# A mixer that modulates at the evictions of transposed tiles, with eight decay pairs in flight and two banks for the summed states

## What was changed

The output projection now makes the transposed result (`oT`), which ScalarE scales by a column per channel as it evicts it; TensorE transposes it back, and VectorE adds it to x straight from PSUM. The second normalisation is transposed before it is modulated; ScalarE scales and shifts it at that eviction, and TensorE transposes the modulated tile back for the copy in DRAM, which ScalarE evicts. GpSimd loses its three passes over a 128x1024 tile for each batch, and the broadcast load of the modulation rows goes. The ring of decay pairs has eight places and ScalarE's lead is seven. The summed states alternate between two banks, and the other jobs share two instead of three. At each step TensorE sums before it makes scan inputs. The jobs of every engine have new steps (not all shown), and the moments of batches 1 to 7 are taken before the first batch's step sizes.

```diff
-DA_RING = 4
+DA_RING = 8
 H_RING = 4
-ACT_LEAD = 3
+ACT_LEAD = 7
...
+        oT = xn1[:, :, :].rearrange("p a n -> p (a n)").rearrange("p (k t) -> p k t", k=KD)
+        h2 = xn2
...
-        y_ps = psum[:, 4, :]
+        y_ps = psum[:, 4:6, :]
...
-            return psum[:, 5 + place[(name, i)] % 3, :]
+            return psum[:, 6 + place[(name, i)] % 2, :]
...
-            def load_mod_b(p):
-                if later(p):
-                    sp.wait_ge(h2_ready, p)
-                sp.dma_start(mod_b[:, :, :], mod_dram[bass.ds(p, 1), 2 * D:5 * D].rearrange("a (k n) -> (a k) n", k=3)
-                             .partition_broadcast(P)).then_inc(mod_b_loaded, 16)
...
+            def set_now2(p):
+                if later(p):
+                    pool.wait_ge(h2T_copied, KD * p)
+                pool.tensor_copy(now2[:, :], mods2[:, bass.ds(p, 1), :].rearrange("p a n -> p (a n)")).then_inc(now2_ready, 1)
...
-            def residual(p):
-                pool.wait_ge(o_scaled, 2 * (p + 1))
-                xs = x_all[:, bass.ds(TT * p, TT), :]
-                pool.tensor_tensor(xs, xs, xn2[:, :, :], ALU.add).then_inc(x1_ready, 1)
-            def norm2_scale(p):
-                pool.wait_ge(xn2_ready, p + 1)
-                pool.tensor_tensor(xn2[:, :, :], xn2[:, :, :], spread(mod_b[:, 2, :], TT), ALU.mult).then_inc(h2_step, 1)
-            def norm2_shift(p):
-                pool.wait_ge(h2_step, p + 1)
-                if later(p):
-                    pool.wait_ge(h2_stored, 16 * p)
-                pool.tensor_tensor(h2[:, :, :], xn2[:, :, :], spread(mod_b[:, 1, :], TT), ALU.add).then_inc(h2_ready, 1)
...
-                act.activation(y_tok[:, c % 2, :], y_ps, ACT.Copy).then_inc(y_copied, 1)
-            def copy_h2T(i, p):
-                act.wait_ge(h2T_ready, KD * p + i + 1)
-                act.activation(h2T[:, i, :], bank("h2T", i), ACT.Copy).then_inc(h2T_copied, 1)
+                act.activation(y_tok[:, c % 2, :], y_ps[:, c % 2, :], ACT.Copy).then_inc(y_copied, 1)
+            def scale_oT(k, p):
+                act.wait_ge(oT_ready, KD * p + k + 1)
+                if k == 0:
+                    act.wait_ge(now2_ready, p + 1)
+                    act.wait_ge(hT_ready, min(KD * (p + 3), KD * BATCH) if isinstance(p, int) else KD * (p + 3))
+                act.activation(oT[:, k, :], bank("oT", k), ACT.Copy, scale=now2[:, k:k + 1]).then_inc(oT_scaled, 1)
+            def modulate_h2T(k, p):
+                act.wait_ge(h2T_ready, KD * p + k + 1)
+                if k == 0 and later(p):
+                    act.wait_ge(hr_ready, 2 * p)
+                act.activation(h2T[:, k, :], bank("h2T", k), ACT.Identity, bias=now2[:, KD + k:KD + k + 1],
+                               scale=now2[:, 2 * KD + k:2 * KD + k + 1]).then_inc(h2T_copied, 1)
+            def copy_h2(i, p):
+                act.wait_ge(hr_ready, 2 * p + i + 1)
+                if i == 0:
+                    act.wait_ge(h2T_ready, KD * (p + 1))
+                act.activation(h2[:, 2 * i:2 * i + 2, :].rearrange("p a n -> p (a n)"), bank("hr", i), ACT.Copy).then_inc(h2_ready, 1)
...
-                if g == 0 and (c > 0 or later(b)):
-                    pe.wait_ge(y_copied, CB * b + c)
+                if g == 0 and (c > 1 or later(b)):
+                    pe.wait_ge(y_copied, CB * (b - 1) + CB - 1 + c)
...
+            def out_proj(k, p, b):
+                if k == 0:
+                    pe.wait_ge(yg_ready, CB * (p + 1))
+                bank_free(pe, "oT", k, b)
+                for c in range(CB):
+                    ins = pe.matmul(bank("oT", k), w_out[:, c, k * P:(k + 1) * P], yg[:, c, :], start=(c == 0), stop=(c == CB - 1))
+                ins.then_inc(oT_ready, 1)
+            def residual_rows(i, p, b):
                 if i == 0:
-                    pe.wait_ge(yg_ready, CB * (p + 1))
-                bank_free(pe, "o", i, b)
+                    pe.wait_ge(oT_scaled, KD * (p + 1))
+                bank_free(pe, "xr", i, b)
                 for a in range(2):
-                    for c in range(CB):
-                        ins = pe.matmul(bank("o", i)[:, a * D:(a + 1) * D], yg[:, c, (2 * i + a) * P:(2 * i + a + 1) * P],
-                                        w_out[:, c, :], start=(c == 0), stop=(c == CB - 1))
-                ins.then_inc(o_ready, 1)
-            def transpose_h2(i, p, b):
-                if i == 0:
-                    pe.wait_ge(h2_ready, p + 1)
-                    if later(p):
-                        pe.wait_ge(lg_ready, p)
-                bank_free(pe, "h2T", i, b)
+                    for k in range(KD):
+                        ins = pe.transpose(bank("xr", i)[:, a * D + k * P:a * D + (k + 1) * P],
+                                           oT[:, k, (2 * i + a) * P:(2 * i + a + 1) * P], ident_f[:, :])
+                ins.then_inc(xr_ready, 1)
...
+            def transpose_xn2(k, p, b):
+                if k == 0:
+                    pe.wait_ge(xn2_ready, p + 1)
+                bank_free(pe, "h2T", k, b)
                 for tt in range(TT):
-                    ins = pe.transpose(bank("h2T", i)[:, tt * P:(tt + 1) * P], h2[:, tt, i * P:(i + 1) * P], ident_f[:, :])
+                    ins = pe.transpose(bank("h2T", k)[:, tt * P:(tt + 1) * P], xn2[:, tt, k * P:(k + 1) * P], ident_f[:, :])
                 ins.then_inc(h2T_ready, 1)
+            def h2_rows(i, p, b):
+                bank_free(pe, "hr", i, b)
+                for a in range(2):
+                    for k in range(KD):
+                        ins = pe.transpose(bank("hr", i)[:, a * D + k * P:a * D + (k + 1) * P],
+                                           h2T[:, k, (2 * i + a) * P:(2 * i + a + 1) * P], ident_f[:, :])
+                ins.then_inc(hr_ready, 1)
...
+                    if j >= SUM_LAG:
+                        sum_states(j - SUM_LAG, b)
+                    elif has_prev:
+                        sum_states(j - SUM_LAG + GPB, b - 1)
                     if j + PE_LEAD < GPB:
                         scan_inputs(j + PE_LEAD, b)
                     elif has_next:
                         scan_inputs(j + PE_LEAD - GPB, b + 1)
-                    if j >= SUM_LAG:
-                        sum_states(j - SUM_LAG, b)
-                    elif has_prev:
-                        sum_states(j - SUM_LAG + GPB, b - 1)
+                    if has_next and j == 1:
+                        transpose_h(b + 1, b)
...
-            def scale_o(i, p):
-                dve.wait_ge(o_ready, 2 * p + i + 1)
-                if i == 0:
-                    dve.wait_ge(mod_b_loaded, 16 * (p + 1))
-                    if later(p):
-                        dve.wait_ge(h2_ready, p)
-                dve.tensor_tensor(xn2[:, 2 * i:2 * i + 2, :], bank("o", i).rearrange("p (a n) -> p a n", a=2),
-                                  spread(mod_b[:, 0, :], 2), ALU.mult).then_inc(o_scaled, 1)
+            def residual(i, p):
+                dve.wait_ge(xr_ready, 2 * p + i + 1)
+                xs = x_all[:, bass.ds(TT * p + 2 * i, 2), :]
+                dve.tensor_tensor(xs, bank("xr", i).rearrange("p (a n) -> p a n", a=2), xs, ALU.add).then_inc(x1_ready, 1)
...
+            dve.wait_ge(x_loaded, 16)
+            norm1_moments(1, 1, BATCH)
             copy_bt(0)
             delta_of(0, 0)
             delta_of(1, 0)
-            dve.wait_ge(x_loaded, 16)
-            norm1_moments(1, 1, BATCH)
-            dve.wait_ge(mod_stored, 16)
```

More of the change, by code:

```diff
@@ L173, in mixer @@
+         xn2_ready, hr_ready, h2_ready, h2_stored, h2T_ready, h2T_copied, lg_ready, lg_copied) = (S[n] for n in names.split())
         c_loaded = [sem(f"c_loaded{q}") for q in range(4)]
         b_loaded = [sem(f"b_loaded{q}") for q in range(NHALF)]
[L177 to L186, removed]
@@ new lines, in mixer @@
+        jobs = [("hT", 0, 2, 1, hT_copied), ("hT", 1, 2, 1, hT_copied), ("duT", 2, 4, 0, duT_copied),
+                ("yt", 3, 4, -1, yg_ready), ("xin", 0, 4, 1, xin_copied), ("xin", 1, 4, 1, xin_copied),
+                ("xin", 2, 4, 1, xin_copied), ("xin", 3, 4, 1, xin_copied), ("oT", 0, 2, -1, oT_scaled),
+                ("oT", 1, 2, -1, oT_scaled), ("z", 0, 4, 1, z_copied), ("z", 1, 4, 1, z_copied),
+                ("z", 2, 4, 1, z_copied), ("z", 3, 4, 1, z_copied), ("xr", 0, 2, -1, x1_ready),
+                ("xr", 1, 2, -1, x1_ready), ("conv", 0, 4, 1, conv_copied), ("conv", 1, 4, 1, conv_copied),
+                ("yt", 0, 4, 0, yg_ready), ("raw", 3, 4, 0, delta_ready), ("conv", 2, 4, 1, conv_copied),
+                ("conv", 3, 4, 1, conv_copied), ("duT", 3, 4, 0, duT_copied), ("yt", 1, 4, 0, yg_ready),
+                ("proj", 0, 1, 1, proj_copied), ("bt", 0, 1, 1, bt_copied), ("raw", 0, 4, 1, delta_ready),
+                ("duT", 0, 4, 1, duT_copied), ("raw", 1, 4, 1, delta_ready), ("h2T", 0, 2, -1, h2T_copied),
+                ("h2T", 1, 2, -1, h2T_copied), ("yt", 2, 4, 0, yg_ready), ("lg", 0, 1, -1, lg_copied),
```

(233 more changed lines are left out.)

144 lines of the change are left out of this document (61 added, 83 removed).

## What the kernel has to compute

```python
mod = (_silu(c) @ wmod).reshape(8, 6, 1, -1)
sa, ca, ga, sb, cb, gb = (mod[:, i] for i in range(6))
ga = (2 * (ga >= 0) - 1) * jnp.maximum(jnp.abs(ga), 0.25)      # gb likewise
h = _layernorm(x) * (1 + ca) + sa
x = x + ga * mixer(h)
h = _layernorm(x) * (1 + cb) + sb
x = x + gb * experts(h)                   # 64 experts, 4 for each token

def mixer(h):                             # 512 channels, 16 states each
    x_in, z = split(h.astype(BF) @ in_proj_w.T)
    u = _silu(causal_conv(x_in))          # 4 taps for each channel
    dt_raw, B, C = split(u @ x_proj_w.T)  # 64, 16, 16
    delta = softplus(dt_raw @ dt_proj_w.T + dt_proj_b)
    # for each token: s = exp(delta * A) * s + delta * u * B ; y = sum(s * C)
    y = scan(u, delta, A, B, C) + u * D_skip
    return (y * _silu(z)) @ out_proj_w.T
```

## Where the time went without the edit

| | us |
|---|---|
| median of three runs | 1345.12 (1340.31 to 1349.52) |
| profiled execution, its own time | 1348.06 |
| its span in the trace | 1346.3 |
| busy in the span: PE / DVE / ACT / POOL | 851.2 / 914.3 / 828.2 / 996.6 |

### One profiled run, no edit

The page is one execution under the profiler, slowest core; times in us unless marked ns, Lnnn a source line. Parts: engine busy times, 40 slices in busy tenths (PEclk is TensorE's granted clock), DMA queues, the critical chain, the costliest instruction groups (busy, mean ns, idle before and its releaser), DMA issues. The chain is left out here.

```text
span 1346.3 us, 23683 instructions
## 1 busy us (share of the span) xinstructions
PE 851.2 (63%) x6997; PEld 676.4 (50%) x7044; DVE 914.3 (68%) x1489; ACT 828.2 (62%) x1601; POOL 996.6 (74%) x763
## 2 busy tenths in 40 slices
PE   5377787777877877778776722479999986800000
PEld 1165666656666666566665620148777764600000
DVE  2398998989889988899899918973333331245554
ACT  3778888797898887978976420467777763500000
POOL 2187999999999998999999930027777774377776
PEclk8678999899999998999999965559999997855555
DMA  8411504316034052060340019317767779744444
GB/s 278 65 63 1 127 1 47 109 28 112 18 29 126 1 83 74 28 111 18 29 127 1 28 55 348 112 31 204 208 199 203 203 183 125 137 146 131 130 132 121
DMA packets 156938, 140.56 MB, mean 104 GB/s; under 512 B 78057, under 2 KB 132778, under 8 KB 156594
## 3 DMA queue, kind: packets, MB, share of 16 engines
q1 hardware_dynamic: 141490, 97.46, 27.9%
q0 software_dynamic: 15360, 41.96, 14.4%
HBM read 103.28 MB, written 36.09 MB: 104 GB/s over the span
## 5 line engine op out<-in xcount | busy, mean ns | idle before, releaser
L907 DVE TENSOR_TENSOR_SCAN state<-decay,psum 128x512 f32<-128x512 f32 x512 | 580.3, 1199 | 45.0 <-PE psum L723 40.2
L373 POOL TENSOR_TENSOR state<-state,c_all 128x1024 f32<-128x1024 f32 x256 | 541.2, 2137 | 44.2 <-DVE state L907 42.1
L529 ACT ACTIVATE decay<-delta,a_neg 128x512 f32<-128x512 bf16 x512 | 337.4, 714 | 65.0 <-DVE state L907 60.0
L1299 POOL DMA_INDIRECT xg<-h_scratch,token_i x192 | 187.9, 979 | 167.3 <-POOLq L1034 94.0
L723 PE MATMUL psum<-ident_f,state 128*128 128x128 f32 x2048 | 288.5, 287 | 24.9 <-ACT y_tok L537 16.1
L711 PE MATMUL psum<-b_diag,duT 128*128 128x128 bf16 x2048 | 168.8, 229 | 151.3 <-DVE state L907 141.3
L723 PEld LDWEIGHTS psum<-ident_f,state 128*128 128x128 f32 x2048 | 238.1, 150 | 28.6 <-ACT y_tok L537 17.3
L711 PEld LDWEIGHTS psum<-b_diag,duT 128*128 128x128 bf16 x2048 | 128.6, 102 | 203.8 <-DVE state L907 180.2
L1315 DVE COPY w_buf<-weights_sb 128x512 f32 x192 | 85.2, 454 | 191.5 <-PE psum L1364 173.3
L1404 POOL DMA_INDIRECT y_gathered<-y_scratch,slot_i x128 | 121.6, 950 | 59.7 <-issue 38.4
L1357 PE MATMUL psum<-xT,w_buf 128*128 128x128 f32 x768 | 124.6, 287 | 14.1 <-ACT xT L1326 14.0
(11 more groups left out here) (164 smaller groups left out, 1003.3 us busy)
## 6 DMA issues: line engine op xcount, KB each, us to landing
y_scratch<-yb SPq DMA_DIRECT2D x192, 128.0 KB
b_diag<-diag_scratch SPq DMA_DIRECT2D x64, 256.0 KB, 5.3
c_all<-c_scratch SPq DMA_DIRECT2D x32, 512.0 KB, 5.0
weights_sb<-in_keys SPq DMA_DIRECT2D x4, 2048.0 KB, 18.0
weights_sb<-in_values SPq DMA_DIRECT2D x4, 2048.0 KB, 18.0
h_scratch<-h SPq DMA_DIRECT2D x8, 512.0 KB, 3.3
out_dram<-res SPq DMA_DIRECT2D x32, 128.0 KB, 1.7
x_all<-in_x SPq DMA_DIRECT2D x1, 3584.0 KB, 16.8
```

The source lines that it names most:

```text
L373: pool.tensor_tensor(st, st, c_all[:, 2 * g:2 * g + 2, :], ALU.mult).then_inc(pool_done, 1)
L529: ins = act.activation(decay[:, j % DA_RING, i, :], delta[:, c, :], ACT.Exp, scale=a_neg[:, c, n:n + 1])
L907: ins = dve.tensor_tensor_scan(state[:, j % H_RING, i, :], decay[:, j % DA_RING, i, :], scan_in[:, j % 2, i:2 * SEQ:2], 0.0, ALU.mult, ALU ...
L1299: pool.indirect_dma_start(xg[:, j % U, :], None, h2_dram, bass.IndirectOffsetOnAxis(ap=token_i[:, j:j + 1], axis=0)).then_inc(gathered[j % ...
```

## Forecast, written ahead of the run

The prediction had GpSimd fullest before (84 of 90 us a batch) and VectorE the bound after (80 us). About 41 us from the regular part and perhaps 5 from start and tail, taken as 45 off 1345, gave 1300 us, range 1277 to 1325.

## Timing with the edit

Run time went down by 2.5%.

The changed kernel takes 1311.42 us (median of four runs, 1310.87 to 1314.53) against 1344.41 (also four): a ratio of 0.9753, 95% interval 0.9728 to 0.9777, 33 us less.

What follows compares the result with a forecast made beforehand.

Steps and rivals of the forecast that it cites:

- the regular part: Mixer's repeating batches: 90 us a batch falls to 84 to 85, about 41 us over seven and a half batches.
- VectorE would be the bound: Mixer after the change: VectorE keeps 80 us of work a batch, above ScalarE's 78 and GpSimd's 77.
- the 7 us of its three passes: Mixer, GpSimd: three passes of 2.36 us leave each batch, taking its load from 84 to near 77 us.
- the second bank: Mixer, summed states: it takes away TensorE's wait for the evicted sum, 7.9 us in a 340 us window.
- some waits will be left: Mixer: two shared banks and three nearly equal engines leave waits, so 84 to 85 us a batch against 80 of work.
- The start and the tail: Outside the regular part: earlier moments and two passes fewer on the chain to the logits give perhaps 5 us.
- the prediction's rival: Mixer, two shared banks: late scan inputs, 1 us waits at a dozen jobs a batch, 1365 us; slower by over 1%: 0.05.

## Review

### Why the prediction was right in the time and half wrong in the reason

**The time.** It put the kernel at 1300 us, between 1277 and 1325; it came to 1311.42. The batch came out at 83.8 us, where 84 to 85 were expected. But the prediction took the batch of before as 90 us, from a window of 340 us; over the mixer's 681.1 us it was 87.9. So a batch gained 4.1 us and not 5 to 6, and the regular part gave 31.4 us and not 41. (41 and 5 are 46; the sum took off 45.) That VectorE would be the bound, with 80 us of work a batch, holds, but it had paced the kernel before as well: 78.7 us of work and 9.2 of idle time a batch before, 78.4 and 5.4 after. That 4 to 5 us of waits a batch would be left was a guess, and its coming near is in part luck, since the waits that are left are new ones, at other places.

**Wrong: that GpSimd, with 84 us of work in a batch of 90, was the bound, and that the 7 us of its three passes make the gain.** GpSimd was the busiest engine, 94% of the mixer, and its busy time did fall from 640.6 to 591.7 us in the stretch. That was not what held the kernel. With three passes of 1.90 us per batch put back on GpSimd the changed kernel took 1317.75 us, 6 more, with GpSimd 96% busy. With the passes cut out of the old kernel it took 1338.96 for 1344.41. With the passes back its load was 81 us a batch (628.2 over 7.75), and that fitted into a batch of 84.4. (The old passes took 2.36 us each, so the load put back is 5.7 us a batch and not 7.1.)

The Trainium skill (Perfetto Trace Analysis, "Identifying the Most-Contended Engine") says that occupancy identifies the bottleneck and that the engine with the highest is to be optimized first. The runs differ: by that rule it was GpSimd, and its passes were worth 5.5 us cut out of the old kernel and 6.3 us put back into the new one, of 33. The same page ("Optimization Strategy") says that consistent bubbles on the engine that should be saturated can mean too little SBUF or PSUM for the next tile. The trace agrees: the repeated bubble was VectorE's 3.4 to 3.6 us in each of batches 1 to 6, and the place that lacked was a bank of PSUM.

**The main cause: the only bank of the summed states was freed late.** Once in each batch ScalarE put two long SiLU activations, their two table loads (6.4 us together) and four decays ahead of the eviction of a summed block. TensorE waited for the bank, VectorE's ring of states was full, and VectorE stood for 3.4 to 3.6 us: 28.1 us over the eight batches at that one of the 32 pairs (4.8 of it in the first batch, where a late decay ended it). The change gives the sums a second bank, and the wait is gone, though the block is evicted no sooner: the next sums begin 4.7 us before that eviction ends. With the single bank put back and all else as changed the kernel took 1349.84 us, 38 more: without the second bank nothing of the gain is left.

**The condition: the new placement of the jobs.** The second bank comes from the three that the other jobs shared. With two banks for the sums put into the old kernel alone it took 1393.74 us, 49 more, because the jobs in their old order waited for evictions that came late in ScalarE's queue (TensorE 29.5 us for one of these), and the sums behind them: VectorE's stall of 3.5 us became one of 7.4 to 7.8. Only both together gain. The new steps have a share of their own: VectorE's waits ahead of the gate products, 18.0 us before, are gone in the changed kernel and were 4.7 us with the single bank put back, 38.9 with the second bank in the old order.

**Mis-sized: the second bank.** The prediction named it, and VectorE's waits for the sums too, but priced it by TensorE's own wait for the evicted sum, 7.9 us in a window of 340, and gave it no term of its own. What counts is what that wait does downstream: the sum that came late held the ring, and the full ring held VectorE. In the trace of the kernel before, in batch 2, VectorE stood for 3.60 us where TensorE waited 2.02: VectorE was idle 0.31 us before TensorE's wait began, and behind it the sum itself took 1.14 us, with 0.13 until the scan. TensorE's clock has hardly a part in these 3.60 us (granted 1.00 over the wait and 0.89 over the sum); it fell to 0.50 only behind the sum.

**Half right: that some waits will be left.** VectorE's waits for the sums (38.5 us in the stretch) went to none, those of its gate products from 18.0 to none, and new waits for scan inputs of 34.6 us came. About a third is one step too early in TensorE's order: the transposition of the next batch's products waits there for GpSimd (2.45 us) with the scan inputs behind it. Moved one step later, the kernel took 1304.16 us. Another 10.8 us stands at two turns of the program's loop (below), where the kernel before lost 5.3.

**No part of it: the ring of eight decay pairs.** With a ring of four and a lead of three the changed kernel took 1310.53 us, the same, and no scan waited for a decay.

**The start and the tail.** Together 5 us were estimated; the traces show 4.0 and 2.2. With the moments taken earlier the first scan came 11 us earlier (57.3 for 68.5), but VectorE then stood 7.3 us for the step sizes of a later channel block. Of the prediction's rival, that two shared banks make TensorE stand in its order and the kernel end at 1365 us, the mechanism is real: it made the old order 49 us slower. With the new steps the changed kernel did not meet it at that price.

Still open: how much of the gain each part of the placement makes, above all the sums ahead of the scan inputs; that order was not tried by itself.

### What to carry to other kernels

The busiest engine need not be the bound where the engine that paces the work idles at the same step of every round: list the waits of the pacing engine by place in the loop, follow the largest back, and ask which buffer was freed late. Before one PSUM bank is moved from shared jobs to an accumulator, place those jobs anew, since with an in-order queue each bank's next user waits for the last one's eviction, wherever that stands in another queue. A job whose input comes from a third engine belongs behind the work that feeds the pacing engine in that step, not ahead of it.

### What the runs showed of the hardware

In the changed kernel TensorE paid twice for its wait for GpSimd's products of the next batch. After 2.45 us without work its next groups ran at a granted clock of 0.50, and the same eight transposes took 1.91 us that take 1.09 at full clock. Busy time and granted clock of the changed kernel in the wait and behind it:

```profile
core 0: us, PE busy (x) PEld busy (x) DVE busy (x) ACT busy (x) POOL busy (x), PEclk, DMA share, GB/s
...
292.00:294.40 2.40, 0.00 (x0) 0.00 (x0) 2.40 (x3) 2.40 (x6) 2.32 (x4) 0.58 1.35 5
294.50:298.40 3.90, 3.90 (x25) 3.30 (x25) 1.58 (x3) 1.54 (x2) 3.90 (x2) 0.50 1.60 2
299.00:301.00 2.00, 1.81 (x19) 1.55 (x18) 1.66 (x3) 1.94 (x4) 2.00 (x2) 0.95 0.01 0
```

A granted clock of 0.50 is 1.2 GHz. The three groups behind the wait cost 1.7 us more than at full clock (0.41, 0.82 and 0.44, against 0.62, 1.09 and 0.62 us), so the wait of 2.45 us cost 4.1 in TensorE's order.

The loop body holds two batches, and at both of its turns TensorE stood although it waited for no semaphore (the profile calls such a wait "issue"). TensorE and VectorE of the changed kernel there:

```profile
316.14 1.03 PE L790 MATMUL psum<-ident_f,h2T 128*128 128x128 f32 x4 [1.80 <-DVE delta L955]
321.07 1.97 PE L744 MATMUL psum<-ident_f,state 128*128 128x128 f32 x8 [3.90 <-issue]
```

```profile
324.01 1.22 DVE L965 TENSOR_TENSOR_SCAN state<-decay,psum 128x512 f32<-128x512 f32 x1 [5.69 <-PE psum L732]
```

It stood for 3.90 us here and for 3.62 at the other turn, and VectorE's waits there are 5.7 and 5.2 us. The Trainium skill (Runtime: NRT & Kernel Launch, "Instruction fetch mechanics") says that a taken branch to a page that is not loaded stalls the engine until it is fetched. The trace agrees as far as it goes: in the mixer gaps of this length without a semaphore stand only at the two turns; that the fetch is their cause was not tried.
